# Graph convolution: ScalarE unpacks the radial weights from PSUM, VectorE works on four edge columns an instruction

**Trace summary.** The page is one execution under the profiler, slowest core; times in us unless marked ns, Lnnn a source line. Parts: engine busy times, 40 slices in busy tenths (PEclk is TensorE's granted clock), DMA queues, the critical chain, the costliest instruction groups (busy, mean ns, idle before and its releaser), DMA issues.

```text
span 2373.8 us, 11880 instructions
## 1 busy us (share of the span) xinstructions
PE 816.4 (34%) x2563; PEld 420.7 (18%) x2563; DVE 1390.2 (59%) x1903; ACT 323.9 (14%) x428; POOL 1405.7 (59%) x1261
## 2 busy tenths in 40 slices
PE   9659999001002600000037777730003691000000
PEld 2134554001002200000013333310002560000000
DVE  9967886492213178925979999999407426191000
ACT  0056665000000001200110000002001130010000
POOL 7875777797677781872067773002870058547776
PEclk9879999555555755555555555555555695555555
DMA  3295444410000111001021221001001010100000
GB/s 99 66 347 189 123 131 115 158 61 1 5 9 9 15 60 56 10 11 58 12 83 41 44 48 30 19 4 57 10 16 51 35 29 7 63 17 25 25 25 19
DMA packets 74626, 129.56 MB, mean 55 GB/s; under 512 B 32541, under 2 KB 57758, under 8 KB 72166
## 3 DMA queue, kind: packets, MB, share of 16 engines
q1 hardware_dynamic: 24214, 69.63, 7.9%
q0 software_dynamic: 40064, 18.67, 5.6%
q10 hardware_dynamic: 10320, 40.98, 4.8%
HBM read 61.47 MB, written 57.58 MB: 50 GB/s over the span
## 4 chain that ended last, share of the span: by engine, by line
POOL 43%; DVE 23%; issue 18%; PE 8%; DMA 6%; ACT 1%; DVEq 1%; SPq 0%; POOLq 0%; ACTq 0%; PEldq 0%
POOL bufG L654 8%; POOL ring_rows L620 8%; POOL out L632 7%; POOL landing L659 6%; POOL cand_feeders L654 5%; POOL xd L642 4%; PE ps L737 4%; DVE bufB L2034 3%; DVE bufN L2046 2%; PE ps L935 1%; POOL messages L659 1%; DVE bufB L1360 1%; DMA ring_rows<-xd 1%; POOL short_slots L659 1%; DVE bufA L1348 1%
## 5 line engine op out<-in xcount | busy, mean ns | idle before, releaser
L654 POOL DMA_INDIRECT bufG<-edge_table,x_src_i x138 | 191.9, 1390 | 418.4 <-DMA edge_table<-xd 239.9
L901 PE MATMUL ps<-w2c_sb,bufN 65*128 65x384 f32 x392 | 266.3, 864 | 152.1 <-DVEq L2045 80.9
L620 POOL DMA_INDIRECT ring_rows<-edge_table,ring_idx x196 | 191.6, 977 | 176.1 <-DMA ring_idx<-src_slot_i 116.2
L642 POOL DMA_INDIRECT xd<-in_x,dst_i x196 | 245.4, 1252 | 62.0 <-issue 59.4
L632 POOL DMA_INDIRECT out<-ring_rows,ring_idx x196 | 202.1, 1031 | 105.2 <-issue 57.8
L620 POOL DMA_INDIRECT ring_rows<-node_records,ring_idx x196 | 192.6, 982 | 83.2 <-issue 61.1
L901 PEld LDWEIGHTS ps<-w2c_sb,bufN 65*128 65x128 f32 x392 | 124.9, 332 | 292.5 <-issue 180.6
L659 POOL DMA_INDIRECT landing<-bufG,x_own_i x138 | 144.7, 1048 | 42.1 <-issue 42.1
L1449 DVE TENSOR_TENSOR xs<-xs,bufG 128x1344 f32<-128x1344 f32 (+1 forms) x15 | 21.9, 1463 | 233.2 <-DMA bufG<-landing 232.1
L818 PE MATMUL ps<-bufB,link_f 128*128 128x32 f32 x10 | 3.2, 412 | 401.5 <-DVEq L1521 311.9
L654 POOL DMA_INDIRECT cand_feeders<-feeders,cand_slot_i x64 | 108.0, 1687 | 24.3 <-issue 19.2
(11 more groups left out here) (452 smaller groups left out, 2211.0 us busy)
## 6 DMA issues: line engine op xcount, KB each, us to landing
bufB<-in_x ACTq DMA_DIRECT2D x27, 512.0 KB, 3.9
out<-bufB ACTq DMA_DIRECT2D x25, 512.0 KB, 2.7
edge_table<-xd SPq DMA_DIRECT2D x12, 672.0 KB, 3.0
bufG<-landing SPq DMA_DIRECT2D x12, 672.0 KB, 5.9
node_records<-bufA SPq DMA_DIRECT2D x4, 1700.0 KB, 6.6
node_records<-bufG SPq DMA_DIRECT2D x4, 1700.0 KB, 8.8
bufN<-in_wt_cols ACTq DMA_DIRECT2D x30, 224.0 KB, 3.4
bufG<-in_x SPq DMA_DIRECT2D x4, 1600.0 KB, 11.0
```

Source lines behind the costliest of these rows:

```text
L620: pool.indirect_dma_start(ring_rows[:, h, c * width:(c + 1) * width], None, table, bass.IndirectOffsetOnAxis(ap=ring_idx[:, h, c:c + 1], a ...
L642: pool.indirect_dma_start(xd[:, c, :], None, x[0:NR, :], bass.IndirectOffsetOnAxis(ap=dst_i[:, c:c + 1], axis=0)).then_inc(xd_landed, 16)
L654: pool.indirect_dma_start(dest(c), None, table, bass.IndirectOffsetOnAxis(ap=idx[:, c:c + 1], axis=0)).then_inc(landed, 16)
L901: mm(ps[:, k % 6, 0:R_DIM], hid[s][:, c * P:(c + 1) * P], w2c_sb[:], start=True, stop=True).then_inc(r_ready, 1)
```

**Timings so far.**

| what | value |
|---|---|
| time, median of 3 (lowest to highest) | 2373.94 us (2373.04 to 2376.92) |
| profiled execution: its own time, its span | 2375.63 us, 2373.8 us |
| busy over the span: TensorE, VectorE, ScalarE, GpSimd | 816.4, 1390.2, 323.9, 1405.7 us |
| third layer's groups | from 1224.3 us to about 1576 us of the span |
| granted TensorE clock in that stretch | 0.50 |

**Computes.**

```python
R = jax.nn.relu(abs_distances[:, None] @ w1 + b1) @ w2 + b2     # (E, 384)
Y = spherical_harmonics(rel_vec)
Fj = features[src]
for i, (mo, lo) in enumerate(RS):            # RS = [(8, 0), (8, 1)]
    acc = jnp.zeros((E, mo, 2 * lo + 1))
    for j, (mi, li) in enumerate(RS):
        n_lf = 2 * min(lo, li) + 1
        Rb = R[:, r_off:r_off + sz].reshape(E, mo, mi, n_lf)
        Fb = Fj[:, _F_OFFS[j]:_F_OFFS[j + 1]].reshape(E, mi, 2 * li + 1)
        for k, lf in enumerate(range(abs(lo - li), lo + li + 1)):
            acc = acc + _NORM[i] * jnp.einsum('euv,ef,evi,ofi->euo', Rb[..., k], Y[:, lf*lf:(lf+1)**2], Fb, W3J[lo, lf, li])
out = out.at[dst].add(msg)
```

**Change tried.** ScalarE now waits for each pair of columns, copies its 384 weights per column out of PSUM into SBUF as 512 (the last 128 twice, in the order in which they are multiplied), and frees the banks. VectorE multiplies four columns in place in one instruction and sums them in another; two buffers of four columns alternate, and the last piece of a group has two columns. The feature row grows from 40 to 64 numbers a column (two more small copies a group), so that each of its four blocks of 16 stands beside its block of weights. ScalarE makes the hidden rows of the next group between its copies.

```diff
-                        pe.wait_ge(r_used, (i + 1) * (U // 2) + back)
+                        pe.wait_ge(w_ready, (i + 1) * (U // 2) + back)
...
+            def expand(i, q):
+                if q % 2 == 0:
+                    act_e.wait_ge(w_free, 4 * i + q // 2 + 1)
+                act_e.wait_ge(r_ready, U * i + 2 * q + 2)
+                b = 2 * q % 6
+                to = weights[q // 2 % 2][:, (q % 2) * 2:(q % 2) * 2 + 2]
+                rr = ps[:, b:b + 2, 0:R_DIM].rearrange("p c (b k) -> p c b k", b=3)
+                A(to[:, :, 0:4:3, :], rr[:, :, 0:2, :], ACT.Copy)
+                A(to[:, :, 1:3, :], rr[:, :, 2:3, :].to_broadcast([P, 2, 2, 2 * MULT * MULT]), ACT.Copy).then_inc(w_ready, 1)
...
+            with act_e.Fori(0, GROUPS - 1) as i:
+                for q in range(PAIRS):
+                    expand(i, q)
+                    if q in (3, PAIRS - 1):
+                        hidden_rows(i + 1, q // 4)
...
-                    note(V.tensor_scalar(feats[:, :, 4 * MULT:FW], feats[:, :, 2 * MULT:3 * MULT], -1.0, None, ALU.mult))
+                    note(V.tensor_scalar(feats[:, :, 5 * MULT:6 * MULT], feats[:, :, 2 * MULT:3 * MULT], -1.0, None, ALU.mult))
+                    note(V.tensor_copy(feats[:, :, 4 * MULT:5 * MULT], feats[:, :, 3 * MULT:4 * MULT]))
+                    note(V.tensor_copy(feats[:, :, 6 * MULT:FW], feats[:, :, 0:2 * MULT]))
                     settle()
...
-                        note(V.tensor_tensor(
-                            prods[q % 3][:, :, 0:4 * MM].rearrange("p c (k f) -> p c k f", k=2 * MULT),
-                            rr[:, :, 0:4 * MM].rearrange("p c (k f) -> p c k f", k=2 * MULT),
-                            f[:, :, 0:2 * MULT].unsqueeze(2).to_broadcast([P, 2, 2 * MULT, 2 * MULT]), ALU.mult))
-                        for o in range(2):
-                            multiplied[q] = note(V.tensor_tensor(
-                                prods[q % 3][:, :, (4 + 2 * o) * MM:(6 + 2 * o) * MM].rearrange("p c (u f) -> p c u f", u=MULT),
-                                rr[:, :, 4 * MM:R_DIM].rearrange("p c (u f) -> p c u f", u=MULT),
-                                f[:, :, (2 + o) * MULT:(4 + o) * MULT].unsqueeze(2).to_broadcast([P, 2, MULT, 2 * MULT]),
-                                ALU.mult))
...
-                        summed[q] = note(V.tensor_reduce(
-                            sums[:, 2 * q:2 * q + 2].rearrange("p c m u -> p c (m u)"),
-                            prods[q % 3].rearrange("p c (k f) -> p c k f", f=2 * MULT), AX.X, ALU.add))
...
+                    for k, (first, n) in enumerate(PIECES):      # (0, 4), (4, 4), (8, 4), (12, 2)
+                        dve.wait_ge(w_ready, group * (U // 2) + U // 2 + (first + n) // 2)
+                        w = weights[k % 2][:, 0:n].rearrange("p c b (u f) -> p (c b) u f", u=MULT)
+                        f = feats[:, first:first + n, :].rearrange("p c (b f) -> p (c b) f", f=2 * MULT)
+                        note(V.tensor_tensor(w, w, f.unsqueeze(2).to_broadcast([P, 4 * n, MULT, 2 * MULT]), ALU.mult))
+                        settle()
+                        V.tensor_reduce(sums[:, first:first + n].rearrange("p c m u -> p (c m u)"),
+                                        w.rearrange("p b u f -> p (b u) f"), AX.X, ALU.add).then_inc(w_free, 1)
+                    dve.wait_ge(w_free, group * len(PIECES) + 2 + len(PIECES))
```

More of the change, by code:

```diff
@@ L312, in gnn_kernel @@
         frame = bufB[:, 0:9 * T].rearrange("p (j m i) -> p j m i", m=3, i=3)
-        FW = 5 * MULT
+        FW = 8 * MULT
+        WB = 2 * MULT * MULT
+        weights = [bufB[:, 9 * T + k * 16 * WB:9 * T + (k + 1) * 16 * WB].rearrange("p (c b k) -> p c b k", c=4, b=4)
+                   for k in range(2)]
+        assert 9 * T + 32 * WB <= T * D
         DW = NB * D
@@ L433, in gnn_kernel @@
         r_ready = sem("r_ready")
-        r_used = sem("r_used")
+        w_ready = sem("w_ready")
+        w_free = sem("w_free")
         LOADS = 14
@@ L1102, in _, with hidden_rows @@
                 act_e.dma_start(wrow[s], wt_rows[s].partition_broadcast(HID)).then_inc(wrow_in[s], 16)
[L1103 to L1111, removed]
+            def hidden_rows(i, s):
+                act_e.wait_ge(wrow_in[s], 16 * (i + 1))
+                act_e.wait_ge(hid_free, 2 * i + s + 1)
+                A(hid[s][0:HID, :], wrow[s], ACT.Relu, bias=b1_sb[:, 0:1], scale=w1_sb[:, 0:1]).then_inc(hid_ready, 1)
+                act_e.wait_ge(hid_ready, 2 * i + s + 1)
+                act_e.dma_start(wrow[s], wt_rows[bass.ds(2 * i + s + 2, 1)].rearrange("a c -> (a c)")
+                                .partition_broadcast(HID)).then_inc(wrow_in[s], 16)
+            def expand(i, q):
[7 more added lines that the diff above has]
+                A(to[:, :, 1:3, :], rr[:, :, 2:3, :].to_broadcast([P, 2, 2, 2 * MULT * MULT]), ACT.Copy).then_inc(w_ready, 1)
+            PAIRS = U // 2
+            act_e.sem_inc(w_ready, PAIRS)
+            for s in range(2):
+                hidden_rows(0, s)
+            with act_e.Fori(0, GROUPS - 1) as i:
[3 more added lines that the diff above has]
+                        hidden_rows(i + 1, q // 4)
+            for q in range(PAIRS):
+                expand(GROUPS - 1, q)
             for s in range(2):
@@ L1966, in rooms @@
                     at += size
-            MM = MULT * MULT
             feats, turned_in, sums = rooms(bufN, 4 * C7 * P, (U, FW), (U, 3, MULT, 3), (U, 4, MULT))
@@ L1972, in _ @@
             sums = sums.rearrange("p (c m u) -> p c m u", c=U, u=MULT)
-            prods = list(rooms(bufB, 9 * T, *[(2, 8 * MM)] * 3, (U, MULT, 3, 3)))
-            turned_out = prods.pop().rearrange("p (c u i m) -> p c u i m", c=U, u=MULT, m=3)
-            prods = [t.rearrange("p (c k) -> p c k", c=2) for t in prods]
+            turned_out = turned_in.rearrange("p c m v i -> p (c m v i)").rearrange("p (c u i m) -> p c u i m", c=U, u=MULT, m=3)
             from_g = turned_in.rearrange("p c m v i -> p (c m v i)")[:, 0:U * D].rearrange("p (j d) -> p j d", d=D)
-            dve.sem_inc(r_used, U // 2)
-            PAIRS = U // 2
-            PER = 13 + 4 * PAIRS
+            dve.sem_inc(w_free, 2)
+            PIECES = [(0, 4), (4, 4), (8, 4), (12, 2)]
+            PER = 15 + len(PIECES)
             base = done[0]
@@ L2016, in _ @@
                     settle()
-                    note(V.tensor_scalar(feats[:, :, 4 * MULT:FW], feats[:, :, 2 * MULT:3 * MULT], -1.0, None, ALU.mult))
+                    note(V.tensor_scalar(feats[:, :, 5 * MULT:6 * MULT], feats[:, :, 2 * MULT:3 * MULT], -1.0, None, ALU.mult))
+                    note(V.tensor_copy(feats[:, :, 4 * MULT:5 * MULT], feats[:, :, 3 * MULT:4 * MULT]))
+                    note(V.tensor_copy(feats[:, :, 6 * MULT:FW], feats[:, :, 0:2 * MULT]))
                     settle()
-                    multiplied, summed = {}, {}
@@ L2049, in _ @@
-                    settle()
+                    for k, (first, n) in enumerate(PIECES):
[6 more added lines that the diff above has]
+                                        w.rearrange("p b u f -> p (b u) f"), AX.X, ALU.add).then_inc(w_free, 1)
@@ L2052, in _ @@
                         note(V.tensor_tensor(turned_out[:, :, :, :, m],
-                                             sums[:, :, 1 + m, :].unsqueeze(3).to_broadcast([P, U, MULT, 3]),
+                                             sums[:, :, (3, 1, 2)[m], :].unsqueeze(3).to_broadcast([P, U, MULT, 3]),
                                              fr[:, :, m, :].unsqueeze(2).to_broadcast([P, U, MULT, 3]), ALU.mult))
```

**Outcome.** New time over old: 0.9975, so close to no change.

The changed kernel takes 2368.81 us (median of 20 runs, 2365.04 to 2371.85) against 2374.14 us before, measured again beside it (median of 20, 2370.93 to 2376.92). The ratio is 0.9975, with a 95% interval of 0.9969 to 0.9981: faster by 0.25%, between 4.5 and 7.4 us. The profiled execution spans 2363.8 us.

What follows compares the result with a forecast made beforehand. VectorE was taken to bound the stretch: 0.8 us a group saved, less two copies of 0.15 us each, leaves about 0.5, times 14 groups 7 us. Forecast 2367 us, 2358 to 2375 in 8 of 10 cases.

Steps and rivals of the forecast that it cites:

- VectorE bounds, ScalarE and TensorE are hidden: 14-group stretch: VectorE has almost no idle time; ScalarE's copies (some 11 us of 25) and TensorE's matmuls (12 us) stay hidden.
- Part saved: VectorE's multiplications and sums in a group: fewer instructions, 28 to 8, bring 16.8 us to 16.0, 0.8 us less.
- the strongest way to the other side: Multiplication before its sum: wait and two copies cost 0.3 us a piece more, or ScalarE's copies late; about 2383 us; slower 0.09.
- The copies: Two small VectorE copies added a group beside the instruction with -1, estimated at 0.15 us each.
- The two 0.15 us: The estimated time of each of the two small VectorE copies added to a group.

**Why the prediction was right, and which terms were mis-sized.**

The main cause is the number of columns in an instruction. VectorE bounds this stretch, and its elements did not change: 512 products and 512 summed inputs a column. With four columns an instruction its multiplications and sums take 16.07 us a group instead of 16.83; with two columns an instruction, all else as in the changed kernel, they take 16.83 us again and the kernel 2379.62 us against 2368.81. The kernel as changed gains 0.31 us a group, 4.4 us in the trace of 14 groups, and 0.25% in the times (4.5 to 7.4 us).

- **VectorE bounds, ScalarE and TensorE are hidden: right.** The multiplications and sums have under 4 us of idle time before them in the whole stretch. ScalarE's copies of 512 elements out of PSUM take 595 to 598 ns on average, where 0.6 us was estimated.
- **Part saved, forecast 0.8 us a group: right, 0.76.** The multiplication of 2,048 elements was put at 2.28 us and the next start after a sum at 2.2; they measured 2.29 and 2.21.
- **The wait of each multiplication for its own result, named as the strongest way to the other side: small, but real.** From the start of a multiplication to its sum it is 2.32 us, from the sum to the next multiplication, which waits for no result, 2.21, though both instructions take 2.29 us. Paid four times a group it leaves a gain. Paid seven times, with two columns an instruction, it cancels all that half the instructions save. The size of the wait is read from these starts; no run leaves it out.
- **The copies, forecast 0.3 us a group: mis-sized, 0.44.** Without the two copies a group takes 24.39 us instead of 24.87, and 0.05 us of that difference is a wait for gathered rows, told below. The two 0.15 us were guessed. Where the larger one takes 0.26 us, the two cost about 0.35 us. In six of 14 groups it takes 0.50 us, and the two cost about 0.55. Each of these six started 0.54 us behind a gather's start, and once the gathers had ended it took 0.27 us; so the slow copy goes with the gathers, but why that moment matters is open. This is the larger part of why 4.4 us came where 7 were forecast.
- **GpSimd was left out of the sum: missed.** With weights and features both in SBUF a gather that starts under a multiplication ends only 0.8 us behind it, and the mean rises from 961 to 1,476 ns. With the multiplication's first operand taken from a fixed PSUM row, and ScalarE copying as much, it is 963 ns, and a group takes 24.77 us instead of 24.87: half of the 0.10 is late gathered rows, half a copy that is slow in fewer groups. Held gathers keep step with VectorE: 14 start in a group on average and 14 are used, against 19 to 20 started before. That is why they cost so little, and why a group 0.48 us shorter did not run into them.

The sum: without the copies a group is 0.79 us shorter than before the change (24.39 against 25.18), of which 0.76 are the multiplications and sums. The copies take back 0.44 and the late gathered rows 0.05. That leaves 0.30 us a group, against 0.31 measured and 0.5 forecast.

The size of the forecast is in part luck. The times moved by 5.3 us where this stretch gives 4.4, which brought 2368.81 us nearer to the 2367 forecast. The range of 2358 to 2375 also held the time before, 2373.94, so lying within it says little of the mechanism; the group's parts say more.

**What to carry to other kernels.**

When VectorE has no idle time, count its elements first; if a change leaves them alone, price only instruction starts, waits for results and added small copies. Twice the columns an instruction pays only once it outweighs the waits that a new order brings, so time both sizes. When an operand moves from PSUM to SBUF, look at GpSimd as well: a DMA that it issues may be held for as long as the instruction with two SBUF operands runs. Count then how many of them a stage still gets through and how many it uses: here both are 14, and no lead builds up.

**What the runs showed of the hardware.**

- 2,048 fp32 products take VectorE 2,284 ns with an operand in PSUM and 2,285 ns with both in SBUF: the source makes no difference to its own time.
- A gather of GpSimd that starts under a two-operand SBUF multiplication ends 0.81 to 0.82 us after the multiplication does (all 52 in the changed kernel), whether that is one of 2.28 or of 1.22 us; under a sum, with a single input, it takes its usual 0.94 us.
- A copy of 224 fp32 elements from SBUF to SBUF on VectorE takes 0.26 us, and 0.50 us where a gather had started 0.54 us before it: six of 14 groups in the changed kernel, three of 14 where the gathers ended early, none once they had ended.
- Slower gathers were free in one kernel (24.39 us a group at 1,428 and at 963 ns) and cost 0.10 us a group in another (24.87 against 24.77). In the first the last gather of a late group ended 6.1 to 6.6 us ahead of the group, in the second 4.0 to 4.4 us.
